# Running the dense products one unit ahead of the gathered batches, and sharing the mask work with ScalarE, in a graph network kernel

## The edit

- In the max passes TensorE, VectorE and ScalarE do the dense products, the folds and the masks of the next unit in the body of each unit, and none in the last body of a pass.
- In chunks 0, 3, 6 and 9 of the 13 of a round (from the third chunk of all on) ScalarE makes the far half too, with an Abs and a Relu of 128x2048, one part behind the near half.
- The rows that the scan multiplies by were built per unit (VectorE widened a column, TensorE transposed it, ScalarE copied it). Now all of them are transposed once at the start, stored in a table, and loaded by DMA once a round. The copy `keep_b` is gone.
- In the sum pass the first products of the next batch (`hidden`) are issued one group earlier in most batches. At the ends of the passes some mask loads and masks change places.

```diff
+def far_by_scalar(g):
+    return g >= ABUF and g % CHUNKS in (0, 3, 6, 9)
+def part_before(J, u, part):
+    return (J, u, part - 1) if part else ((J, u - 1, 3) if u else (J - 1, U, 3))
...
+    def next_unit(J, u):
+        return (J, u + 1) if u < U else (J + 1, 0)
...
 # sync_program
-                if last and k == 3:
+                if last and k in (4, 6):
                     sp.wait_ge(low_stored, 16 * ND)
-                    for g in range(LBUF):
-                        load_low(g)
+                    load_low(k // 2 - 2)
...
-                    sp.wait_ge(far_made, g - LBUF + 1)
+                    if far_by_scalar(g - LBUF):
+                        sp.wait_ge(far_made_too, far_on_scalar(g - LBUF))
+                    else:
+                        sp.wait_ge(far_made, far_by_vector(g - LBUF))
...
+            def load_passes(J):
+                if J or ph == 2:
+                    sp.wait_ge(scanned, (J + turn) * U)
+                sp.dma_start(pass_in[:, :, :], pass_tab[J * K:J * K + U, :].unsqueeze(0).to_broadcast([D, U, P])).then_inc(pass_loaded, 16)
...
+                if u == 0:
+                    load_passes(J)
...
                 if ph == 0:
+                    load_low(2)
+                    sp.wait_ge(node_in, 16 * 3 * BNC)
                     store_places(NX - 2, (NX - 2) % 2)
...
 # tensor_program, sum pass
-                    if g == 1 and not last:
+                    if g == (1 if k in (K_FIRST, K_THIRD) else 0) and not last:
...
+                        if is_int(b, 0):
+                            pe.wait_ge(h_copied, B_NG)
                         hidden(J, k + 1, b + 1)
...
 # tensor_program, max passes
-            def row(n, q):
-                pe.wait_ge(pass_ready, n + 1)
-                nc.tensor.matmul(ps_chain[0:D, ROW], pass_bc[:, q, :], ident[:, :], start=True, stop=True).then_inc(row_ready, 1)
+            def dense_ahead(J, u, part):
+                J1, u1 = next_unit(J, u)
+                if J1 < BT:
+                    dense(J1, u1, part)
...
-                if parts:
-                    dense(J, u, 0)
+                dense_ahead(J, u, 0)
                 if u:
                     extract(n - 1, b - 1, u - 1)
...
-                    row(n, u % 2)
...
 # scalar_program
+            def far_mask_too(g):
+                n = len(chunk_cells(g)) * P
+                to = a_sb[:, g % ABUF, 1, :, 0:n]
+                nc.scalar.activation(to, low_in[:, g % LBUF, :, 0:n], ACT.Abs, bias=minus_far[:, 0:1]).then_inc(distance_ready, 1)
+                act.wait_ge(distance_ready, g + 1 + far_on_scalar(g))
+                nc.scalar.activation(to, to, ACT.Relu, bias=one_col[:, 0:1], scale=-1.0).then_inc(far_made_too, 1)
...
                 turn = (of - 1) * BT
+                J0, u0, part0 = part_before(J, u, part)
+                for p in unit_chunks_done(u0, part0):
+                    g = (J0 + turn) * CHUNKS + p + ABUF
+                    if g < 2 * BT * CHUNKS and far_by_scalar(g):
+                        far_mask_too(g)
...
-                    copy_row(n)
...
             def tail():
                 if ph == 0:
                     near_mask(0)
-                    near_mask(1)
...
                 sums_turned(BNC - 1)
+                if ph == 0:
+                    near_mask(1)
...
 # vector_program
-                    if cell == chunk_cells(g - ABUF)[-1] and g < 2 * BT * CHUNKS:
+                    if cell == chunk_cells(g - ABUF)[-1] and g < 2 * BT * CHUNKS and not far_by_scalar(g):
                         far_mask(g)
...
-                    v.tensor_scalar(keep_b[:, q, :], tiles_of(keep, b), 0.0, None, ALU.add).then_inc(keep_copied, 1)
                     v.tensor_scalar(hot_head[:, q, :], iota1[:, :], head_rel[:, bass.ds(b, 1)], None, ALU.is_equal)
-                    v.tensor_scalar(pass_bc[:, q, :], ones[:, 0:D], passes[:, bass.ds(b, 1)], None, ALU.mult).then_inc(pass_ready, 1)
...
-                if not begun_before(J, u):
-                    cells(J, u, 0)
+                cells_ahead(J, u, 0)
                 if u:
                     scan(J, n - 1, u - 1)
...
-                if u < U:
-                    dve.wait_ge(keep_copied, n + 1)
+                if 0 < u < U:
                     steps(J, u, n, 0)
...
-                if not begun_before(J, u):
-                    cells(J, u, 1)
+                cells_ahead(J, u, 1)
+                if u == 0:
+                    steps(J, u, n, 0)
```

More of the change, by code:

```diff
@@ L840, in chunk_cells, with far_by_vector, far_on_scalar @@
     return range(g % CHUNKS * CQ, min((g % CHUNKS + 1) * CQ, CELLS))
+def far_by_scalar(g):
+    return g >= ABUF and g % CHUNKS in (0, 3, 6, 9)
+def far_by_vector(g):
+    return sum(1 for i in range(g + 1) if not far_by_scalar(i))
+def far_on_scalar(g):
+    return sum(1 for i in range(g + 1) if far_by_scalar(i))
 def cells_through(g):
@@ L915, in build_by_batch @@
     low_tab = nc.dram_tensor("b_low_tab", (NX, CELLS * P), BF16).ap()
+    pass_tab = nc.dram_tensor("b_pass_tab", (BNB, P), BF16).ap()
     xidx_tab = nc.dram_tensor("b_xidx_tab", (P, NX * XT), I32).ap()
@@ L929, in build_by_batch @@
     goes_on = sb("goes_on", [P, BNB])
-    keep_b = sb("keep_b", [P, 2, BG])
     iota1 = sb("iota1", [P, P])
@@ L935, in build_by_batch @@
     minus_low = sb("minus_low", [P, 1])
+    minus_far = sb("minus_far", [P, 1])
     one_col = sb("one_col", [P, 1])
@@ L940, in build_by_batch @@
     hot_head = sb("hot_head", [P, 2, P])
-    pass_bc = sb("pass_bc", [P, 2, D])
-    pass_row = sb("pass_row", [D, P])
+    pass_in = sb("pass_in", [D, U, P], BF16)
     held = sb("held", [D, 2, P + 1])
@@ L1003, in build_by_batch @@
         prefix = sb("prefix", [P, 1], F32, early)
+        pass_sb = sb("pass_sb", [BNB, P], BF16, early)
         ones_g = sb("ones_g", [P, BG], F32, early)
@@ L1076, in build_by_batch @@
     low_stored, low_loaded = sem("b_low_stored"), [sem(f"b_low_loaded{i}") for i in range(LBUF)]
-    distance_ready, near_made, far_made = sem("b_distance_ready"), sem("b_near_made"), sem("b_far_made")
+    distance_ready, near_made, far_made, far_made_too = (sem("b_distance_ready"), sem("b_near_made"), sem("b_far_made"),
+                                                         sem("b_far_made_too"))
     places_ready, comp_ready, comp_copied, xidx_ready, x_stored = (sem("b_places_ready"), sem("b_comp_ready"), sem("b_comp_copied"),
@@ L1080, in build_by_batch @@
     edges_stored, place_split = sem("b_edges_stored"), sem("b_place_split")
-    hot_ready, pass_ready, keep_copied, step_done, extracted = (sem("b_hot_ready"), sem("b_pass_ready"), sem("b_keep_copied"),
+    hot_ready, step_done, extracted = (sem("b_hot_ready"),
                                                                 sem("b_step_done"), sem("b_extracted"))
@@ L1085, in build_by_batch @@
     held_moved = sem("b_held_moved")
-    row_ready, row_copied = sem("b_row_ready"), sem("b_row_copied")
+    pass_made, pass_T, pass_copied, pass_stored, pass_loaded = (sem("b_pass_made"), sem("b_pass_T"), sem("b_pass_copied"),
+                                                                sem("b_pass_stored"), sem("b_pass_loaded"))
     head_ready, head_copied = sem("b_head_ready"), sem("b_head_copied")
@@ L1109, in ms_banks @@
         return ps_ms_end if ph == 0 and is_int(j, BNC - 1) else ps_ms[ph]
-    def begun_before(J, u):
-        return is_int(J, 0) and u == 0
+    def next_unit(J, u):
+        return (J, u + 1) if u < U else (J + 1, 0)
     def straight(body, tail, n):
@@ L1159, in sync_program @@
         sp.wait_ge(bounds_ready, 1)
+        sp.wait_ge(pass_copied, 1)
+        sp.dma_start(pass_tab[:, :], pass_sb[:, :]).then_inc(pass_stored, 16)
         for ph in range(3):
@@ L1368, in sync_program @@
                 sp.wait_ge(low_stored, 16 * NX)
+                sp.wait_ge(pass_stored, 16)
                 load_parts(0, len(M3_PARTS) - 2)
@@ L1587, in dense @@
                         pe.wait_ge(near_made, g + 1)
-                        pe.wait_ge(far_made, g + 1)
+                        if far_by_scalar(g):
+                            pe.wait_ge(far_made_too, far_on_scalar(g))
+                        else:
+                            pe.wait_ge(far_made, far_by_vector(g))
                     for h in range(2):
@@ L1597, in dense @@
                     mm.then_inc(cell_ready, 1)
-            def row(n, q):
-                pe.wait_ge(pass_ready, n + 1)
-                nc.tensor.matmul(ps_chain[0:D, ROW], pass_bc[:, q, :], ident[:, :], start=True, stop=True).then_inc(row_ready, 1)
+            def dense_ahead(J, u, part):
+                J1, u1 = next_unit(J, u)
+                if J1 < BT:
+                    dense(J1, u1, part)
             def extract(n, b, u):
                 pe.wait_ge(step_done, n * (BG - 1) + (BG - 1))
-                pe.wait_ge(row_copied, n + 1)
+                if u:
+                    pe.wait_ge(head_copied, n)
+                elif n:
```

(82 more changed lines are left out.)

## The program it belongs to

```python
edge_index = jnp.stack([src, dst])
# layer 0 (sum)
h = relu(edge_attr @ W1.T + b1); w = h @ W2.T + b2
agg = segment_sum(w * x[src], dst)
x = layernorm(x + relu(x @ Ws.T + bs + agg @ Wn.T + bn))
# layer 1, two such steps (max)
m = relu(h @ Wp + bp)
agg = segment_max(m[src], dst);  agg = where(isfinite(agg), agg, 0)
h = h @ Ws + agg @ Wn + b        # relu after the first; l2-normalised after both
x = layernorm(x + h)
```

## Baseline

| | |
|---|---|
| measured | 4892.91 us (4858.89 to 4896.58) |
| profiled execution | 4896.0 us, span 4894.2 us |
| TensorE matmul busy | 4398.3 us (90%) |
| GpSimd busy | 3609.5 us (74%) |
| VectorE busy | 3580.9 us (73%) |
| ScalarE busy | 1943.8 us (40%) |
| chain that ended last | GpSimd 47%, TensorE 30%, issue 16% |

### One profiled run, no edit

How to read it: one execution, slowest core, us unless ns; L and a number is a source line. 1 busy time by engine, 2 the same in 40 slices (tenths; PEclk the granted TensorE clock), 3 DMA queues, 4 the chain that set the end, 5 groups by cost and what they waited for, 6 DMA issues and landing times.

```text
span 4894.2 us, 78582 instructions
## 1 busy us (share of the span) xinstructions
PE 4398.3 (90%) x24436; PEld 3373.3 (69%) x24436; DVE 3580.9 (73%) x8638; ACT 1943.8 (40%) x2320; POOL 3609.5 (74%) x3477
## 2 busy tenths in 40 slices
PE   6988898898899998889999999999799999999996
PEld 5877787787788887756666666666466666566664
DVE  5565655565656665578888888888588888888886
ACT  1122211121211211255556565655355555555552
POOL 7777777776777777277777777777377777777774
PEclk9965655555655565599999999999899999999998
DMA  4656665554556665655556555556455555555552
GB/s 89 66 85 69 82 73 72 76 83 66 77 69 80 84 81 83 107 129 121 134 123 135 127 127 122 137 128 153 122 118 123 125 130 119 124 122 130 120 127 67
DMA packets 602850, 514.92 MB, mean 105 GB/s; under 512 B 328689, under 2 KB 511666, under 8 KB 602018
## 3 DMA queue, kind: packets, MB, share of 16 engines
q1 hardware_dynamic: 491586, 340.56, 31.3%
q0 software_dynamic: 110944, 170.63, 24.8%
HBM read 449.97 MB, written 60.89 MB: 104 GB/s over the span
## 4 chain that ended last, share of the span: by engine, by line
POOL 47%; PE 30%; issue 16%; DVE 2%; ACT 2%; another core or an unknown queue 2%; DMA 1%; POOLq 0%; SPq 0%; ACTq 0%; DVEq 0%
POOL b_ring L1417 32%; POOL b_ring L1397 9%; PE b_ps L1497 9%; PE b_ps L1508 8%; POOL b_x_ring L1427 6%; PE b_ps L1594 4%; PE b_ps L1488 2%; PE b_ps L1522 1%; PE b_ps L1472 1%; PE b_ps L1611 1%; PE b_ps L1457 1%; ACT b_hT L1823 1%; PE b_ps L1512 1%; PE b_ps L1459 1%
## 5 line engine op out<-in xcount | busy, mean ns | idle before, releaser
L1417 POOL DMA_INDIRECT b_ring<-b_m_tab,b_src_idx x1568 | 1757.2, 1121 | 624.6 <-issue 562.1
L1594 PE MATMUL b_ps<-b_a_sb,b_m_sb 128*96 128x512 bf16 x8232 | 1904.1, 384 | 96.5 <-DVE b_acc L2273 89.4
L1397 POOL DMA_INDIRECT b_ring<-x_rows,b_src_idx x1563 | 1501.0, 960 | 498.3 <-issue 468.4
L1594 PEld LDWEIGHTS b_ps<-b_a_sb,b_m_sb 128*96 128x96 bf16 x8232 | 1003.7, 125 | 802.2 <-DVE b_acc L2273 117.9
L2273 DVE TENSOR_TENSOR b_acc<-b_ps,b_acc 96x512 f32<-96x512 f32 x1316 | 899.9, 684 | 233.9 <-PE b_ps L1594 182.4
L1497 PEld LDWEIGHTS b_ps<-b_w2a_sb,b_hT 97*128 97x128 f32 x3126 | 658.3, 307 | 373.8 <-issue 254.5
L1497 PE MATMUL b_ps<-b_w2a_sb,b_hT 97*128 97x96 f32 x3126 | 726.3, 403 | 200.0 <-ACT b_hT L1823 126.9
L1874 ACT ACTIVATE b_a_sb<-b_low_in,b_minus_low 128x2048 bf16<-128x2048 bf16 (+1 forms) x364 | 690.3, 1896 | 87.6 <-PE b_ps L1594 78.4
L1508 PE MATMUL b_ps<-b_ring,b_hot 128*128 128x96 f32 x3126 | 702.1, 396 | 3.1 <-issue 2.9
L1876 ACT ACTIVATE b_a_sb<-b_a_sb,b_one_col 128x2048 bf16<-128x2048 bf16 (+1 forms) x364 | 693.0, 1904 | 11.9
L1508 PEld LDWEIGHTS b_ps<-b_ring,b_hot 128*128 128x128 f32 x3126 | 661.4, 308 | 5.0 <-issue 4.8
(11 more groups left out here) (181 smaller groups left out, 3860.1 us busy)
## 6 DMA issues: line engine op xcount, KB each, us to landing
b_low_in<-b_low_tab SPq DMA_DIRECT2D x336, 512.0 KB
b_ea_sb<-b_ea SPq DMA_DIRECT2D x112, 256.0 KB
b_ring<-b_m_tab,b_src_idx POOLq DMA_INDIRECT x1568, 3.5
b_ring<-x_rows,b_src_idx POOLq DMA_INDIRECT x1563
b_agg<-b_agg_tab SPq DMA_DIRECT2D x42, 336.0 KB
b_m_tab<-b_m_out SPq DMA_DIRECT2D x28, 504.0 KB, 3.0
b_agg_tab<-b_rows_out SPq DMA_DIRECT2D x224, 48.0 KB
b_m_tab<-b_m_sb SPq DMA_DIRECT2D x28, 336.0 KB
```

Source lines behind the costliest of these rows:

```text
L1397: pool.indirect_dma_start(ring[:, s, t, :], None, x_rows, bass.IndirectOffsetOnAxis(src_idx[:, s, t:t + 1], 0)).then_inc(gathered0[s][t // ...
L1417: pool.indirect_dma_start(ring[:, u, t, :], None, m_tab[ph - 1], bass.IndirectOffsetOnAxis(src_idx[:, u, t:t + 1], 0)).then_inc(gathered1[ ...
L1594: mm = nc.tensor.matmul(ps_cell[cell_bank(cell)][0:D, :].rearrange("p (s n) -> p s n", s=ND), m3_sb[:, j, part3, :], a_sb[:, g % ABUF, h, ...
```

## Expected

GpSimd's gathers were taken to pace the two max passes, with TensorE the runner-up. From 4893 us, 60 (max passes), 12 (seams) and 5 (first pass) came off, giving 4816 us, range 4760 to 4872.

## Measured

Slower: a run takes 4.8% more time than it did.

The changed kernel took 5130.73 us (median of 4 runs, 5111.98 to 5142.02) beside 4894.74 us for the kernel before (median of 4 runs, 4858.89 to 4914.57): a ratio of 1.0479, 95% interval 1.0422 to 1.0535. It is slower by 4.8%, where 4816 us were forecast.

A forecast was written before the change was run, and what follows sets the result against it.

The forecast's parts named there:

- 12 at the seams: Between passes, masks off the chain and a SyncE queue not held by mask waits should give about 12 us.
- 5 in the sum pass: In the first pass, earlier hidden products win at most the 26.7 us GpSimd waited for TensorE; 5 us counted.
- The lead: In the max passes, moving one unit from each pass's last body to its first removes no work; no gain or cost counted.
- GpSimd's stall beside VectorE: In the max passes, a gather spanning VectorE's far mask takes 1.93 us, not 0.94; about 11 us a round lost.
- 83 us less gather time: In the max passes, handing 4 of 13 masks to ScalarE saves 3.0 us a round, 83 us over 28 rounds.
- 60 of the 83 us: Max-pass gain counted, since TensorE needs some 88.5 of a 93 us round and will not always keep up.
- The way to a slower kernel: ScalarE's far halves delay copies and masks, TensorE stalls, rounds grow to 98.2 us: about 4960 us; slower by over 1%: 0.09.

## Afterwards

### Why the prediction was wrong

**What it said.** Of 4893 us, 60 would go in the two max passes because GpSimd, which paces them, is held up less by VectorE's far masks; 12 at the seams and 5 in the sum pass. The lead, that is the products, folds and masks of each unit made one unit earlier, was put at nothing. The time would be 4816 us. It was 5130.73 us, 1.0479 times the time before.

**The main cause: the loads of the mask source did not move with the masks.** The lead was given to TensorE, VectorE and ScalarE, not to SyncE. Its loads of the mask source, in chunks of 512 KB, had been three chunks ahead of the masks; a unit is 2.6 chunks (13 in 5 units), so 0.4 of a chunk was left. The masks' waits for this source rose from 16 to 244 us, and SyncE, which had waited 933 and 773 us for masks to free a buffer, waited 1294 us at the store of a batch's rows, with the loads queued behind it. With the loads alone moved one unit earlier the masks' waits fell to 10 us, SyncE's wait at those stores to 31 us, and the ratio from 1.0479 to 1.0192. That is 2.9 of the 4.8 points. The step that failed is the prediction's statement that the lead removes no work and merely moves a unit while GpSimd sets the pace, which put its cost at nothing: it looked at the work of the engines, and not at what else was timed by the same unit counter.

**The second cause: two masks slid in front of ScalarE's node copies.** In the first max pass the last unit of a round held smaller parts, whose masks fell behind the copies. With the lead that body makes the masks of the next round's first unit, and one near mask and one far half, four activations of 2 us, came between the turned nodes and the copies. TensorE waited 6 us a round for them instead of 1.3. Putting the copies first took 48 us off the first max pass with the loads in time and 50 us with the loads late, 0.7 and 0.8 points of the ratio.

**The rest, 1.3%: in all likelihood the lead itself.** With both repaired and the far halves back on VectorE the ratio is 1.0131 (1.0084 to 1.0179). What else of the change is left in that kernel, the pass rows by DMA and the new order in the sum pass and at the seams, was not taken out by any run. The dense parts of unit 4, 9 cells of which the last must wait for the fold of the cell two before it, where the others wait for that of the cell four before, now run in the body of unit 3, between the steps of a gathered batch, instead of in the body without one. TensorE waits there 1.6 us for the last step of the batch and 1.8 us for the fold, where before it waited neither time, and the 28 extraction matmuls after the first wait take 4.83 us instead of 3.34. A round of the first max pass takes 102.4 us instead of 96.9; by the traces that pass is 59 us longer than in the kernel before, and the second 11 us. A variant with other part sizes was not tried, so that the parts are the reason is read from the timeline and not shown by a run.

**GpSimd's stall beside VectorE was read rightly, its worth was not.** The forecast was 83 us less gather time with four of 13 far masks a round made by ScalarE. Moving them took 88 us off it with the lead and its loads in time (2118 to 2030 us), and 63 us in the kernel before (2107 to 2044 us). Beside VectorE's mask a gather takes 1.75 us, beside ScalarE's 0.94 us. The Trainium skill, in "SBUF — State Buffer", "SBUF: two separate sides", describes such a stall: an operation of VectorE in a two-port mode keeps GpSimd from writing the descriptors of its DMAs. The trace agrees as to the stall; in which mode the mask runs, no run here shows. But the prediction booked 60 of the 83 us although its own numbers had TensorE 187 to 189 us busy in 200. The kernel before with only these masks moved to ScalarE took 4880.37 us, ratio 0.994 (0.989 to 0.9989), which is about 29 us: by the traces 28 us in the second max pass and nothing in the first, where TensorE reaches 192 of 200 us.

**The way to a slower kernel was named for the wrong reason.** It was to be ScalarE, clogged by the far halves, so that TensorE sets the length of a round, at 4960 us. TensorE did come to set it. But with all far halves back on VectorE, and nothing else altered, the kernel took 5170.3 us, 1.0523 times the time before: their load on ScalarE is not the cause. It does lengthen TensorE's wait for the node copies (83.3 us with it, 36.1 without), and the first max pass was 34 us shorter without it, but the second 30 us longer.

**The seams and the sum pass.** GpSimd's wait at the seam between the max passes grew from 62.5 to 119.3 us instead of shrinking, so the other engines ended the pass further behind the last gather. The sum pass was 9 us shorter after, within the 78 us by which seven kernels with the same sum pass differ here.

### What to carry to other kernels

When a stage is moved ahead by one unit, list everything whose issue is tied to the same counter, the DMA queue's loads above all, and work out how many buffers of lead are left after the move; here three chunks became 0.4. Look at what an in-order queue puts behind each wait: SyncE's row stores and ScalarE's copies had nothing to do with the change, and cost through their place in the program. And when one engine fills a stretch and the next is busy 95% of it, a saving on the first is worth at most that 5%, and nothing once the second gets a new wait.

### What the hardware showed that was not expected

Short gaps of TensorE can cost more than themselves. In the changed kernel with the loads moved too, the node copies first and all far halves on VectorE, TensorE was busy without a break, then idle for 1.59 us, and its clock fell behind the gap. The same stretch in four windows (busy us of PE, PEld, DVE, ACT, POOL, then the granted clock):

```profile
2722.00:2729.90 7.90, 7.90 (x38) 4.44 (x36) 7.50 (x15) 5.71 (x6) 6.38 (x6) 1.00 0.39 78
2729.90:2731.80 1.90, 0.31 (x3) 0.18 (x2) 1.84 (x7) 0.00 (x0) 1.29 (x3) 1.00 0.44 130
2731.80:2736.40 4.60, 4.60 (x30) 4.60 (x30) 2.83 (x8) 0.00 (x0) 3.69 (x4) 0.67 0.79 222
2736.50:2741.00 4.50, 4.50 (x26) 2.93 (x25) 2.28 (x5) 1.03 (x3) 3.49 (x3) 0.97 0.43 88
```

The clock was 1.00 up to the gap, 0.67 on average over the 4.6 us after it, a mix of the levels 2.4 and 1.2 GHz, and back at 0.97 then: 1.59 us of waiting brought 1.5 us more of slow matmuls (4.83 us, where the same 28 took 3.34 us in the kernel before, without a gap). The other rounds of that pass repeat it (4.8 us behind each such gap). The length of the gap alone does not decide: in the kernel before, TensorE waits 3.2 us once a round in the first max pass, and the 28 matmuls behind that took 3.3 us in some rounds and up to 6.03 us in others. The Trainium skill, in "TensorE: Matmul & The Clock Gate", "Part 1: The HAM clock gate", has the clock set by how busy TensorE has been recently, at the same two levels; the trace agrees. The first max pass, with new waits in each round, ran at a granted clock of 0.90 to 0.94 after the change (stretches of 200 us from 2300 to 3300 us), where it had run at 0.97 to 1.00. From 2140 to 3400 us the mean was 0.99 before and 0.93 after, 0.95 with the loads moved, and 0.98 with the node copies first as well (0.95 with the far halves then back on VectorE). So a lower clock is part of what late loads and blocked copies cost; how large a part was not separated.
